# Item 0's keys and queries projected straight into the rows where they are read, in a cross-attention and expert kernel

## What was changed

Item 0's keys and queries are no longer copied by transfers. TensorE projects each quarter of the heads three times, into the three groups of 32 rows, in the scores' two banks; ScalarE writes the high part of all 96 rows into `qk_in`, and VectorE overwrites the 32 rows of the low part. Item 1 keeps the old way, and its transfers carry one item's columns. Item 1's keys are masked by GpSimd. The weights of keys and queries are loaded by themselves, those of the values, the second pair's inputs and contexts are issued behind them by SyncE, and the contexts of items 4 to 7 behind the first pair's transfers. VectorE normalises items 0 and 1 in ScalarE's place. `q_bank` and `k_bank` are gone: pair 1 uses `front` and `qk_ps` like the others. All four orders are new; the first lines of two are shown.

```diff
-DVE_KEYS = (0, 1)
+DVE_KEYS = (0,)
...
-warm:9 turn_k:0 warm:10 warm:11 warm:12 warm:13 warm:14 warm:15 project_k:0
-project_v:0 project_v:1 turn_q:0 turn_k:1 turn_k:2 project_q:0 project_v:2 project_k:1 project_k:2
-project_v:3 output_bias:0 turn_q:1 warm:16 warm:17 project_q:1 score:0 project_v:4 project_v:5
-score:1 turn_max:0 score:2 shifted:0 shifted:1 score:3 turn_q:2 shifted:2 turn_k:3
...
+warm:9 turn_k:0 warm:10 warm:11 warm:12 project_k:0 project_k_direct:0 warm:13 turn_q:0
+warm:14 warm:15 warm:16 project_v:0 project_q_direct:0 project_q:0 project_v:1 turn_k:1 score:0
+project_k:1 project_v:2 score:1 project_v:3 turn_max:0 score:2 output_bias:0 shifted:0 shifted:1
+turn_q:1 score:3 shifted:2 turn_k:2 project_q:1 turn_max:1 attend:0 shifted:3 shifted:4
+project_v:4 shifted:5 project_k:2 project_out:0 attend:1 turn_q:2 project_v:5 score:4 project_q:2
...
-preset:0 stats1:0 stats1:1 mean1:0 mean1:1 bias_rows:0 stats1:2 stats1:3 mean1:2
-mean1:3 low_k:0 values:0 values:1 values:2 low_q:0 low_k:1 output_bias:0 keys:0
-keys:1 low_q:1 values:3 low_k:2 maximum:0 stats1:4 stats1:5 mean1:4 mean1:5
-maximum:1 stats1:6 stats1:7 mean1:6 mean1:7 maximum:2 values:4 values:5 maximum:3
...
+preset:0 stats1:0 stats1:1 mean1:0 mean1:1 norm1:0 norm1:1 low_k:0 low_k_direct:0
+bias_rows:0 keys:0 values:0 stats1:2 low_q_direct:0 mean1:2 low_q:0 stats1:3 maximum:0
+mean1:3 values:1 maximum:1 values:2 values:3 maximum:2 low_k:1 output_bias:0 maximum:3
+stats1:4 stats1:5 mean1:4 mean1:5 stats1:6 stats1:7 mean1:6 mean1:7 low_q:1
...
+        def pair_cols(j):
+            return slice(TOK if j == 0 else 0, 2 * TOK), slice(2 * TOK + (KEYS if j == 0 else 0), PK)
+        def q_direct(u):
+            return score_ps[:, TOK * u:TOK * u + TOK]
+        def k_direct(u):
+            return score_ps[:, 512 + KEYS * u:512 + KEYS * u + KEYS]
+        def wait_queries(eng, n):
+            if n == 0:
+                eng.wait_ge(qd_lo_ok, QUART)
+            else:
+                eng.wait_ge(q_in_ok[n // 2], 48)
...
-            eng.wait_ge(k_in_ok[j], 48)
+            if n == 0:
+                eng.wait_ge(kd_lo_ok, QUART)
+            else:
+                eng.wait_ge(k_in_ok[j], 48)
...
             load_x(0, 0, 2)
-            sp.dma_start(ctx_s[:, 4:, :], ctx_d[4:].rearrange("b t d -> t b d")).then_inc(ctx_in[2], 16)
+            sp.wait_ge(kq_in, 16)
+            sp.dma_start(wv_b[:, :], wv_d).then_inc(wv_in, 16)
             load_x(1, 2, 4)
+            sp.dma_start(ctx_s[:, 2:4, :], ctx_d[2:4].rearrange("b t d -> t b d")).then_inc(ctx_in[1], 16)
             sp.dma_start(out_w_s[:, :], out_w_d).then_inc(o_in, 16)
...
             def spread_keys(j):
                 sp.wait_ge(k_hi_ok, j + 1)
-                spread(j, slice(2 * TOK, PK), 0, 0, k_in_ok[j])
-                spread(j, slice(2 * TOK, PK), 0, 2, k_in_ok[j])
+                spread(j, pair_cols(j)[1], 0, 0, k_in_ok[j])
+                spread(j, pair_cols(j)[1], 0, 2, k_in_ok[j])
                 sp.wait_ge(k_lo_ok, j + 1)
-                spread(j, slice(2 * TOK, PK), 1, 1, k_in_ok[j])
+                spread(j, pair_cols(j)[1], 1, 1, k_in_ok[j])
 
             def spread_queries(j):
                 sp.wait_ge(q_hi_ok, j + 1)
-                spread(j, slice(0, 2 * TOK), 0, 0, q_in_ok[j])
-                spread(j, slice(0, 2 * TOK), 0, 1, q_in_ok[j])
+                spread(j, pair_cols(j)[0], 0, 0, q_in_ok[j])
+                spread(j, pair_cols(j)[0], 0, 1, q_in_ok[j])
                 sp.wait_ge(q_lo_ok, j + 1)
-                spread(j, slice(0, 2 * TOK), 1, 2, q_in_ok[j])
+                spread(j, pair_cols(j)[0], 1, 2, q_in_ok[j])
 
...
             spread_queries(0)
+            sp.dma_start(ctx_s[:, 4:, :], ctx_d[4:].rearrange("b t d -> t b d")).then_inc(ctx_in[2], 16)
             load_x(2, 4, 8)
...
-            act.dma_start(qkv_s[:, :], qkv_d).then_inc(qkv_in, 16)
-            act.dma_start(ctx_s[:, 2:4, :], ctx_d[2:4].rearrange("b t d -> t b d")).then_inc(ctx_in[1], 16)
+            act.dma_start(kq_s[:, :], kq_d).then_inc(kq_in, 16)
             act.dma_start(mask_s[:, :], mask_d).then_inc(mask_in, 16)
...
+            def high_direct(done, high, bias, mm, cols):
+                act.wait_ge(mm, 1)
+                act.wait_ge(kq_in, 16)
+                for u in range(QUART):
+                    act.activation(qk_in[0:PARTS, 0, u, cols], high(u)[0:PARTS, :], ACT.Identity, bias=bias[0:PARTS, u:u + 1]).then_inc(done, 1)
+            def high_k_direct(n):
+                high_direct(kd_hi_ok, k_direct, bk_q, kd_mm, slice(2 * TOK, 2 * TOK + KEYS))
+            def high_q_direct(n):
+                high_direct(qd_hi_ok, q_direct, bq_q, qd_mm, slice(0, TOK))
...
+            def norm1(n):
+                dve.wait_ge(rs1_ok, 1)
+                dve.tensor_scalar(xln[:, n, :], x_s[:, n, :], mv1[:, n, 0:1], rs1[:, n:n + 1], ALU.subtract, ALU.mult).then_inc(xln_dve, 1)
+            def low_direct(done, high, bias, hi_ok, cols, part):
+                dve.wait_ge(hi_ok, QUART)
+                for u in range(QUART):
+                    rows = slice(QD * part, QD * part + QD)
+                    dve.scalar_tensor_tensor(out=qk_in[rows, 0, u, cols], in0=high(u)[rows, :], scalar=bias[rows, u:u + 1],
+                                             in1=qk_in[rows, 0, u, cols].bitcast(F32), op0=ALU.add, op1=ALU.subtract).then_inc(done, 1)
+            def low_k_direct(n):
+                low_direct(kd_lo_ok, k_direct, bk_q, kd_hi_ok, slice(2 * TOK, 2 * TOK + KEYS), 1)
+            def low_q_direct(n):
+                low_direct(qd_lo_ok, q_direct, bq_q, qd_hi_ok, slice(0, TOK), 2)
...
+            def direct(mm, w, out, moving):
+                for u in range(QUART):
+                    for part in range(3):
+                        last = pe.matmul(out(u)[QD * part:QD * part + QD, :], w.rearrange("p (c u) -> p u c", u=QUART)[:, u, :], moving,
+                                         start=True, stop=True)
+                last.then_inc(mm, 1)
+            def project_k_direct(n):
+                pe.wait_ge(cT_ok, 1)
+                pe.wait_ge(kq_in, 16)
+                direct(kd_mm, wk_s, k_direct, cT[:, 0, 0:KEYS])
+            def project_q_direct(n):
+                pe.wait_ge(xT_ok, 1)
+                pe.wait_ge(kq_in, 16)
+                direct(qd_mm, wq_s, q_direct, xT[:, 0, 0:TOK])
...
-                pe.wait_ge(q_in_ok[n // 2], 48)
+                wait_queries(pe, n)
...
```

More of the change, by code:

```diff
@@ L68 @@
[L68 to L79, removed]
@@ new lines @@
+turn_k:3 score:5 project_out:1 project_v:6 turn_q:3 project_k:3 turn_max:2 score:6 project_q:3
+shifted:6 shifted:7 score:7 project_v:7 shifted:8 turn_max:3 score:8 attend:2 shifted:9
+shifted:10 score:9 shifted:11 project_out:2 score:10 turn_max:4 turn_ffn:0 attend:3 shifted:12
+shifted:13 score:11 shifted:14 project_out:3 score:12 turn_max:5 attend:4 shifted:15 shifted:16
+score:13 shifted:17 project_out:4 turn_max:6 score:14 attend:5 shifted:18 turn_ffn:1 score:15
+shifted:19 shifted:20 project_out:5 gate:0 turn_max:7 attend:6 shifted:21 shifted:22 hidden:0
@@ new lines @@
+shifted:23 project_out:6 turn_comb:0 attend:7 hidden:1 project_out:7 down:0 turn_ffn:2 spread_comb:1
+hidden:2 turn_ffn:3 hidden:3 gate:1 spread_comb:2 hidden:4 down:1 spread_comb:3 hidden:5
+spread_comb:4 spread_comb:5 hidden:6 down:2 spread_comb:6 hidden:7 hidden:8 spread_comb:7 down:3
+spread_comb:8 turn_comb:1 hidden:9 down:4 hidden:10 hidden:11 spread_comb:9 spread_comb:10 down:5
+down:6 down:7 spread_comb:11 hidden:12 hidden:13 spread_comb:12 hidden:14 spread_comb:13 down:8
+spread_comb:14 hidden:15 turn_sum:8 spread_comb:15 hidden:16 down:9 spread_comb:16 down:10 down:11
@@ L81 @@
+hidden:17 down_tokens:16 down:12 down:13 down:14 down:15 down_tokens:17 turn_sum:17
 """
 ACT_ORDER = """
[L84 to L88, removed]
+turned_k:0 high_k:0 high_k_direct:0 turned_q:0 high_q_direct:0 high_q:0 turned_k:1 high_k:1 maxima:0
@@ L89 @@
+norm1:2 norm1:3 expo:0 expo:1 turned_q:1 expo:2 turned_k:2 maxima:1 high_q:1
+expo:3 expo:4 norm1:4 expo:5 high_k:2 norm1:5 norm1:6 norm1:7 turned_q:2
+high_q:2 turned_k:3 turned_q:3 maxima:2 high_k:3 high_q:3 expo:6 expo:7 expo:8
+maxima:3 norm2:0 expo:9 expo:10 norm2:1 expo:11 maxima:4 ffn_in:0 split_high:0
 expo:12 expo:13 expo:14 maxima:5 split_high:1 expo:15 expo:16 norm2:2 expo:17
-norm2:3 maxima:6 split_high:2 expo:18 ffn_in:1 expo:19 expo:20 gate_exp:0 maxima:7
+maxima:6 norm2:3 split_high:2 expo:18 ffn_in:1 expo:19 expo:20 gate_exp:0 maxima:7
@@ new lines @@
+stats1:4 stats1:5 mean1:4 mean1:5 stats1:6 stats1:7 mean1:6 mean1:7 low_q:1
+one_over:0 normalise:0 values:4 residual1:0 stats2:0 mean2:0 low_k:2 one_over:1 values:5
+maximum:4 normalise:1 low_q:2 maximum:5 residual1:1 values:6 stats2:1 maximum:6 low_k:3
+low_q:3 mean2:1 maximum:7 values:7 maximum:8 one_over:2 normalise:2 maximum:9 residual1:2
+stats2:2 maximum:10 mean2:2 one_over:3 normalise:3 maximum:11 residual1:3 stats2:3 maximum:12
```

(108 more changed lines are left out.)

46 lines of the change are left out of this document (14 added, 32 removed).

## The computation

```python
def xattn(q, kv):                      # 16 heads of 8, 128 tokens, 77 keys
    qp = (q @ w_q + b_q).reshape(B, Nq, H, D).transpose(0, 2, 1, 3)
    kvp = (kv @ w_kv + b_kv).reshape(B, Nkv, 2, H, D).transpose(2, 0, 3, 1, 4)
    attn = softmax(einsum('bhqd,bhkd->bhqk', qp, kvp[0]) * SCALE)
    out = einsum('bhqk,bhkd->bhqd', attn, kvp[1])
    return out.transpose(0, 2, 1, 3).reshape(B, Nq, C) @ w_out + b_out

def ffn(xf):                           # 16 experts of 64, the best 4 of a token
    g = sigmoid(xf @ gate_w.T); topv, topi = top_k(g, 4)
    combine = scatter(topi, topv / sum(topv))
    h = silu(xf @ e_win) * (xf @ e_vin) * combine
    return silu(xf @ ws_in) * (xf @ vs_in) @ ws_out + h @ e_wout

x = x + xattn(layernorm(x), ctx_1024)
x = x + ffn(layernorm(x))
```

## Where the time went without the edit

| | before |
|---|---|
| device time, median of 3 runs | 116.81 us (116.61 to 117.38) |
| the profiled execution: its own time | 115.96 us |
| span of its slowest core, from first to last instruction | 114.1 us |
| spans of the 8 cores | 112.7 to 114.1 us |
| granted TensorE clock, mean of a core | 0.935 to 0.955 |

### One profiled run, no edit

The page is one execution under the profiler, slowest core; times in us unless marked ns, Lnnn a source line. Parts: engine busy times, 40 slices in busy tenths (PEclk is TensorE's granted clock), DMA queues, the critical chain, the costliest instruction groups (busy, mean ns, idle before and its releaser), DMA issues.

```text
span 114.1 us, 2504 instructions; the slowest of 8 cores (112.7 to 114.1 us)
## 1 busy us (share of the span) xinstructions
PE 103.1 (90%) x886; PEld 85.7 (75%) x886; DVE 77.8 (68%) x179; ACT 61.5 (54%) x117; POOL 59.5 (52%) x71
## 2 busy tenths in 40 slices
PE   6999926699999899898999988999999999999990
PEld 6997816588798787786987755877868878888870
DVE  5534899372278878768699873489996385875811
ACT  0465710077663739979858536586726466625220
POOL 5239250986495297799591136617855357322100
PEclk9999995555599999999999999999999999999998
DMA  2832399700036167900000000000000000030003
GB/s 65 186 116 70 108 193 156 95 4 0 0 109 191 34 155 141 366 7 0 0 6 0 0 0 6 0 3 0 0 0 0 0 0 6 0 90 2 0 0 92
DMA packets 7700, 6.27 MB, mean 55 GB/s; under 512 B 673, under 2 KB 6921, under 8 KB 7689
## 3 DMA queue, kind: packets, MB, share of 16 engines
q1 hardware_dynamic: 6927, 5.64, 21.1%
q10 hardware_dynamic: 762, 0.49, 1.8%
HBM read 3.08 MB, written 0.52 MB: 32 GB/s over the span
## 4 chain that ended last, share of the span: by engine, by line
PE 73%; DVE 17%; issue 6%; ACT 1%; POOL 0%; DVEq 0%; POOLq 0%
PE pv_ps L820 10%; PE exp_ps L805 7%; PE score_ps L716 6%; PE score_ps L780 5%; DVE mx L606 4%; PE acc_ps L770 3%; PE acc_ps L897 3%; PE acc_ps L896 3%; PE acc_ps L898 3%; DVE ga L680 2%; PE front L753 2%; PE qk_ps L770 2%; PE score_ps L884 2%; PE exp_ps L883 2%; PE exp_ps L884 2%
## 5 line engine op out<-in xcount | busy, mean ns | idle before, releaser
L437 POOL TENSOR_TENSOR hid_lo<-hid,hid_hi 128x512 fp32r<-128x512 f32 x14 | 18.0, 1292 | 23.0 <-ACT hid_hi L548 23.0
L495 ACT ACTIVATE pT<-exp_ps 128x512 f32<-128x512 f32 (+1 forms) x24 | 13.5, 596 | 7.3 <-PE exp_ps L805 7.1
L606 DVE TENSOR_REDUCE mx<-score_ps 128x8 f32<-128x616 f32 x16 | 12.7, 793 | 6.7 <-PE score_ps L780 6.6
L310 POOL TENSOR_TENSOR kz<-qk_in,mask_s 112x1232 fp32r<-112x1232 f32 x6 | 13.6, 2262 | 3.8 <-DMA qk_in<-qk_part 3.2
L805 PE MATMUL exp_ps<-qk_in,kz 112*128 112x128 f32 (+1 forms) x96 | 13.7, 281 | 0.1
L805 PEld LDWEIGHTS exp_ps<-qk_in,kz 112*128 112x128 f32 (+1 forms) x96 | 11.7, 184 | 2.0 <-issue 1.0
L780 PE MATMUL score_ps<-kz,qk_in 96*128 96x308 f32 x32 | 9.7, 388 | 2.7 <-DMA qk_in<-qk_part 2.0
L548 ACT CAST hid_hi<-hid 128x512 fp32r<-128x512 f32 x16 | 9.9, 618 | 4.1 <-DVE hid L687 2.5
L612 DVE RECIPROCAL rden<-pv_ps 128x128 f32<-128x128 f32 x8 | 7.6, 955 | 5.2 <-PE pv_ps L820 5.2
L484 ACT CAST qk_in<-exp_ps 16x512 fp32r<-16x512 f32 x8 | 4.6, 575 | 10.7 <-PE exp_ps L792 10.5
L780 PEld LDWEIGHTS score_ps<-kz,qk_in 96*128 96x128 f32 x32 | 5.9, 224 | 3.7 <-issue 3.7
(11 more groups left out here) (184 smaller groups left out, 264.7 us busy)
## 6 DMA issues: line engine op xcount, KB each, us to landing
qk_in<-qk_part SPq DMA_DIRECT2D x12, 128.0 KB, 3.3
qk_in<-qk_part SPq DMA_DIRECT2D x12, 77.0 KB, 3.3
win_f<-in_win SPq DMA_DIRECT2D x2, 288.0 KB, 3.6
vin_f<-in_vin SPq DMA_DIRECT2D x2, 288.0 KB, 4.8
wout_f<-in_wout SPq DMA_DIRECT2D x2, 288.0 KB, 4.6
x_s<-in_x SPq DMA_DIRECT2D x2, 128.0 KB, 4.3
x_s<-in_x SPq DMA_DIRECT2D x1, 256.0 KB, 3.8
out<-win_f SPq DMA_DIRECT2D x1, 256.0 KB, 2.3
```

Source lines behind the costliest of these rows:

```text
L310: return eng.tensor_tensor(kz[:, n % 4, :, :].rearrange("p u (l k) -> p u l k", l=QUART), qk_in[:, j, :, 2 * TOK + KEYS * i:2 * TOK + KEYS ...
L437: pool.tensor_tensor(hid_lo[:, s, :], hid[:, s, :], hid_hi[:, s, :].bitcast(F32), ALU.subtract).then_inc(pool_lo_ok, 1)
L495: act.activation(pT[rows, n % 2, 4 * c:4 * c + 4, :], exp_bank(i)[rows, :].rearrange("p (t q) -> p t q", t=4), ACT.Exp, scale=SCALE).then_ ...
L606: dve.tensor_reduce(mx[:, n, 8 * h:8 * h + 8].rearrange("p (u l) -> p u l", u=2), score_ps.rearrange("p (u c) -> p u c", u=2)[:, :, 0:QUAR ...
```

## Expected

The prediction took TensorE as the limit from about 34 us and sought the gain earlier: 4.2 us less idle time and slow stretch, 1 us of matmuls added, 3.2 us net, 116.8 - 3.2 = 113.6 us, range 111.2 to 116.2 us.

## Timing with the edit

New time over old: 0.952, so faster.

The kernel after takes 111.13 us, the median of 4 runs (111.03 to 113.15), against 116.71 us. Its ratio to the kernel before is 0.952, with a 95% interval of 0.942 to 0.962. Measured again beside the last experiment it took 111.11 us against 115.99 us, a ratio of 0.957 (0.952 to 0.963). So 4.9 to 5.6 us are gained. In some executions the cores of one die (four of the eight) run at a lower clock and the time is longer; the ratios leave such runs out, and the run further down in which only item 1's mask is moved has too few others for a ratio.

What follows compares the result with a forecast made beforehand.

Steps and rivals of the forecast that it cites:

- The limit: TensorE limits the kernel from about 34 us on; what can be won lies earlier.
- The first score: Item 0's first score starts at about 13.5 to 14.5 us instead of 16.52 us, 2 to 3 us earlier.
- Item 1's first score: Item 1's queries still travel by transfer, 4.3 us from subtraction to landing, so its first score comes near 18 us.
- The idle time: TensorE's 4.2 us of idle time between 12 and 24 us, with the slow stretch after: 4.2 us less.
- The added matmuls: Added short matmuls on TensorE give back about 1 us.
- The clock: TensorE's clock, fallen to 0.50 between 12 and 24 us, will probably still drop, as the gaps do not vanish.
- The mask: Item 1 out of VectorE's way, with second score and first maxima ordered earlier: 1 to 2 us before item 1's turn.
- The way to the other side: Items 2 and 3's late loads keep item 2's first score at 28 us or later, TensorE idling at half clock: 118 us.

Runs made afterwards that it cites:

- the last experiment: The kernel after with item 0's transfers back and 18 idle matmuls in TensorE's gap before the first score: 112.25 us, ratio 0.966 to the kernel before.

## Looking back

### Why the forecast fell short

The forecast was 113.6 us, with a range of 111.2 to 116.2 us: 4.2 us less of idle time on TensorE and 1 us of added matmuls. Measured were 111.13 us, just below the range; the gain was 4.9 to 5.6 us instead of 3.2 us.

The main cause of the outcome: the change keeps TensorE's clock up through the stage in which items 0 and 1 are worked off. With nothing changed but idle matmuls on zeroes in TensorE's gaps, the kernel before went from 115.8 to 112.3 us, 3.5 us of the 4.9 to 5.6 us that the change gained, though its first score came no earlier.

- **The limit.** The prediction had TensorE as the limit from about 34 us on and sought the gain ahead of it. That held: the experts' layer starts 5.4 us earlier (54.96 against 60.34 us), and the span is 4.9 us shorter.
- **The first score.** Forecast at 13.5 to 14.5 us by bounds for the short copies and subtractions; measured 12.7 to 13.8 us by core against 16.1 to 16.5 us. The four key copies took 0.96 us together, where the bound had 1.56, and the four subtractions 0.92 us, where it had 1.92. Item 1's first score was forecast near 18 us and came at 16.2 us. The queries' four subtractions took 1.14 us and the mask 1.44 us, where half of the two masks' 3.85 us had been taken. The steps to it fell otherwise, though. The prediction had the keys projected near 8.3 us and their mask ending near 13.4 us, with the queries beside it. The keys' projection started at 6.2 us on core 5 (6.2 to 7.3 us by core), their mask ended at 10.6 us, and on every core the score waited for the queries' subtractions, which ended at 12.5 us on core 5. So the keys were ready nearly 3 us earlier than forecast and the score only about 1 us: that it came near the forecast is in part luck.
- **The idle time.** The sum counted on 4.2 us less idle time for TensorE. Between 12 and 24 us it fell by 3.4 us (from 4.2 to 0.8 us), but some came back elsewhere, and over the whole span it fell by 1.5 us, from 11.0 to 9.5 us. This term was too large. The added matmuls, forecast at 1 us, took 0.77 us for the keys and 1.11 us for the queries.
- **The clock, the step that failed.** The prediction said that the clock would probably still drop, since the gaps would not vanish, and gave it nothing beside the 4.2 us of idle time. Before, it stood at half speed on every core, for some 10 us on four and some 14 us on the others, between 16 and 31 us, with means of 0.935 to 0.955. After, six of eight cores kept full speed in the profiled execution. TensorE's busy time fell by 3.4 us though it was given more matmuls. This term was forecast at nothing and measured 3.5 us, by the kernel before with its gaps filled.
- **The parts.** With item 0's transfers put back and the rest kept, the kernel took 113.8 us: the smaller first load, VectorE's normalisation, item 1's mask on GpSimd and the orders are together worth 2.1 us, the direct projection the other 2.7 us. At full clock, with the gap before the first score filled, the transfers cost only 1.1 us (112.25 against 111.11 us in the same rounds). So the direct projection pays more by cutting TensorE's wait before the first score from about 4.4 to 1.4 us than by starting the scores 1 us earlier.
- **The mask.** The prediction had item 1 out of VectorE's way, together with the new order, as 1 to 2 us before item 1's turn. Moved alone to GpSimd in the kernel before, item 1's mask gained nothing (116.0 against 115.8 us), as VectorE's mask of item 0, beside it, then took 3.77 us instead of 1.44. Put back on VectorE in the kernel after, it cost 3.8 us, about 1 us on cores that kept the clock and the rest on two that lost it.
- **The way to the other side.** The prediction feared that the late inputs of item 2 would keep its first score at 28 us, with TensorE idle at half clock. The score did stay near where it was, 27.1 against 28.2 us, but not for want of inputs: its mask had ended at 26.1 us, and TensorE was busy at full clock with the outputs of items 0 and 1, which the new order has ahead of it. What the added short matmuls cost in time no run tells apart.

The Trainium skill, "TensorE: Matmul & The Clock Gate", section "What's actually happening", says that the throttled clock is the default and that recent activity of the array releases it. The filled kernels here agree: with matmuls on zeroes in its gaps the kernel before had a mean clock of 0.995 and above on every core instead of 0.935 to 0.985, and 3.5 us were won with them. The Trainium skill, "SBUF — State Buffer", section "Who interferes with whom", says that a VectorE instruction with two SBUF inputs contends with a GpSimd instruction that reads SBUF. The trace agrees: a VectorE mask of 1.44 us took 3.77 us beside two such instructions, and where it started 0.05 us ahead of GpSimd's mask, that one took 3.51 instead of 2.26 us.

### What to carry to other kernels

Where a page shows TensorE fully busy at a PEclk of 5, price the fallen clock as a term of its own: the time that dense work spends there at half speed, which an earlier start or a filled gap can give back. To learn how much of a gain is the clock, fill the gaps of the old kernel with idle matmuls; here this found 3.5 of some 5 us without touching the algorithm. A move from VectorE to GpSimd was worth nothing here while it only set the two engines' masks side by side; look first at what the other engine runs at that moment.

### What the runs showed of the hardware

- A fallen clock is not always paid for. In the kernel after, cores 4 and 5 ran at half speed for some 3 us from 14.3 to 14.6 us on and took 109.1 and 109.2 us; core 6 never did and took 109.1 us. A likely reason, not tested by itself, is that the scores and maxima of item 0 follow one another there and TensorE is not the limit. Where two cores lost it for some 10 us, with the mask back on VectorE, they ran into the dense work and took 2 to 3 us more.
- The same program loses the clock on some cores and keeps it on others in one execution: in the kernel after all eight cores waited 1.44 to 1.46 us before the first score, and two of them lost it. With item 1's mask back on VectorE the two cores that lost it ended at 112.4 and 112.8 us and the other six at 109.3 to 110.6 us: the time is that of the unlucky core.
- A VectorE instruction can be held through two GpSimd instructions in a row: 3.77 us for one of 1.44 us, where GpSimd had started first. Where VectorE had started first, by 0.04 to 0.05 us on all eight cores of the kernel with item 0's transfers back, its mask kept its 1.44 us and GpSimd's took 3.51 us instead of 2.26.
- Three short transfers in a row cost more than one's landing time. In the kernel after, item 1's keys were rounded by 7.0 us. SyncE issued four loads until 7.45 us and then the keys' three transfers at 7.5, 8.2 and 8.8 us; they landed after 2.5, 2.4 and 3.7 us, and the mask that needs all of them starts at 12.6 us. Why the third took longer is not shown.
